# Input loads in the order of use, and the output norm as two VectorE operations a block, in an eight-core Mamba-2 layer

## The chip, the cores and the metric

One Trainium2 chip, eight cores, one program on all of them. Time is device time in microseconds (us) of the slowest core. Engines: TensorE (PE in the profile; PEld is its weight load), VectorE (DVE), ScalarE (ACT), GpSimd (POOL), and the sync engine (SP), which issues most transfers.

## The reference, cut to what matters

```python
xn = layernorm(x)                                  # x: 2 sequences x 4096 tokens x 256, fp32
z, xBC, dt = split(xn @ W_in, [512, 1280])         # 512 + 768 + 8 columns
dt  = softplus(dt + dt_bias)
xBC = silu(causal_conv(xBC, 4 taps) + conv_b)
x_, B, C = split(xBC, [512, 640])
y = ssd(x_ * dt, dt * -exp(A_log), B, C) + x_ * D  # state-space scan, 8 heads of 64, state 128
y = y * silu(z)
y = y * rsqrt(mean(y*y) + eps) * rms_w
h = xn + y @ W_out
attn = (h - mean(h)) * rsqrt(var(h) + eps) * ln_g + ln_b
ffn  = tanh(xn @ f1 @ f2 @ f3 + bias)
out  = x + attn + ffn
```

## The kernel before, in words

Each core produces 1024 tokens (8 blocks of 128) of one sequence, a quarter of it. To have the scan's state without talking to another core it also runs over the 3072 tokens before them (24 blocks). Blocks go in groups of three: groups 0 to 7 are the front, taken from the last block backwards, and only feed the state; groups 8 to 10 hold the core's own blocks 0 to 7.

For a group k: GpSimd and VectorE compute the statistics (`norm_stats`, `norm_sums`, `norm_variance`, `norm_scale`, `norm_shift`), ScalarE applies them (`norm_apply`), TensorE transposes (`transpose_x`), ScalarE and VectorE split the result into a high and a low part (`high_part`, `low_part`), so that three fp32r products stand for an fp32 one. `dt_project` and a chain of tiny GpSimd operations (`dt_sum` to `dt_end`, a series) give dt; `decay_exponents`, `sums` and `sums_out` the decays; `combine`, `run_on` and `weights_end` the weights of the tokens. For each of the channel tiles (128 channels; five in the front, six in own groups) TensorE projects into one of two banks (`conv_project`), ScalarE starts the convolution (`conv_in`), VectorE adds three taps (`tap`), ScalarE applies silu (`conv_silu`). A group's first convolution tile needs the three preceding columns (`halo`), which for group k of the front come from group k + 1: group 0's first tile waits for groups 0 and 1. `x_tokens`, `weigh_front` and `states` add each block to the state.

For an own block b: `exponents`, `decay`, `weigh`, `y_diag`, `y_off`, `scale_off`, `skip_x`, `add_skip`, `sum_y`, `apply_gate` (the multiplication with silu(z)), `square` and `rms_scale` (the factor rr of the RMS norm), `transpose_y`, `y_high`, `y_low`, `out_project`, `branch_project` and `branch` (tanh part), `add_input` (adds x + ln_b), and the output norm described below.

The three feed-forward weights are multiplied into one on the chip: `f_inner` (f2 x f3) stands on TensorE between `dt_project(0)` and `transpose_x(1, 0)`, in banks that the transposes use next; it needs all three weights.

Every engine has a queue in order, and the order in which the operations of different groups are interleaved is written out by hand as a list of calls for each engine. Engines meet by semaphores.

Loads before: the sync queue issues x of groups 0 and 1, the conv, B, C and dt columns of W_in (776 KB), x of group 2, the z columns, f1, f2, f3, W_out, rms_w, bias, D, ln_g, ln_b, and then x of group 3 and on. ScalarE issues seven small ones before its own first operation: conv_w, conv_b, dt_bias, A_log three times, the mask `valid`. x has a ring of three group buffers, and `load(k)` waits until group k - 3 is normalized.

Output norm before, for a block b: `last_h`, `last_stats`, `last_sums` on VectorE, `last_variance`, `last_scale` (pow, and minus the mean), `last_shift` on GpSimd, `last_apply` on ScalarE (scale and shift), `last_gain` (times ln_g) and `output` (plus ft, the sum of all the rest) on GpSimd; for block 7 the last two are `final_gain` and `final_output` on VectorE. `output` waits for `res_done`, which `add_input` sets, and for the store two blocks ago.

Of the kernel before, what the change touches and what calls it, by code (L numbers as in the profile page):

```python
# [10 lines left out]
ALU = mybir.AluOpType  # L11
# [30 lines left out]
ZC, CC, FC = 0, DI, DI + CONV  # L42
WC = FC + D
# [11 lines left out]
def log1p_coefficients():  # L55

    w = (1 - np.cos(np.pi * (np.arange(64) + 0.5) / 64)) / 18
    s = np.sqrt(w)
    fit = np.polynomial.Chebyshev.fit(w, 2 * np.arctanh(s) / s, LOG_TERMS - 1, domain=[0, 1 / 9])
    return [float(c) for c in fit.convert(kind=np.polynomial.Polynomial).coef]  # L60

# [39 lines left out]
def program(nc, x, valid, w_in, conv_w, conv_b, dt_bias, a_log, d_skip, rms_w, w_out, ln_g, ln_b,  # L101
            f1t, f2t, f3, f_bias, out):
# [4 lines left out]
    with ExitStack() as ctx:  # L107
# [6 lines left out]
        def sems(name, n):  # L114
# [5 lines left out]
            for n in ("conv0", "conv1", "zf_bank", "yd_bank", "tok0", "tok1", "small", "st_bank")]  # L120
# [13 lines left out]
        rmsw = sb("rmsw", [P, KI])  # L134
        cw = sb("cw", [P, CT, TAPS])
        cb = sb("cb", [P, CT])
        vld = sb("vld", [P, BB])
        dtb = sb("dtb", [P, H])
        a_neg = sb("a_neg", [P, SH])
        d_bc = sb("d_bc", [P, H])  # L140
# [82 lines left out]
        shift2 = sb("shift2", [P, OB])  # L223
# [4 lines left out]
        (l_conv, l_z, l_taps, l_alog, l_bias, l_valid, l_f, l_wo, l_rms, l_skip, l_fb, l_ln) = map(sem, (  # L228
            "l_conv", "l_z", "l_taps", "l_alog", "l_bias", "l_valid", "l_f", "l_wo", "l_rms", "l_skip", "l_fb", "l_ln"))
# [19 lines left out]
        (f_in_psum, ft_done, res_done, bias_done, final_hg, final_out, z_in_psum, gate_done, st2_done, mv2_done, ve2_done, rs2_done, shift2_done, hn_done, hg_done,  # L249
         out_done) = map(sem, (  # L250
             "f_in_psum", "ft_done", "res_done", "bias_done", "final_hg", "final_out", "z_in_psum", "gate_done", "st2_done", "mv2_done", "ve2_done", "rs2_done",
             "shift2_done", "hn_done", "hg_done", "out_done"))
# [29 lines left out]
        def _(sp):  # L282
            def load(k):
# [3 lines left out]
                n = blocks_of(k)  # L287
                sp.dma_start(xin[:, k % RING, 0:n], x_t[:, first_block(k):first_block(k) + n, :]).then_inc(x_loaded[k % RING], 16)

            def store(b):  # L290
                sp.wait_ge(*((out_done, b + 1) if b < OB - 1 else (final_out, 1)))
                sp.dma_start(out_t[:, b, :], obuf[:, b % 2]).then_inc(stored[b % 2], 16)

            w_rows = w_in.rearrange("(k p) n -> p k n", p=P)
# [5 lines left out]
            sp.dma_start(f1s, f1t.rearrange("(k p) n -> p k n", p=P)).then_inc(l_f, 16)  # L300
            sp.dma_start(f2s, f2t.rearrange("(k p) n -> p k n", p=P)).then_inc(l_f, 16)
            sp.dma_start(f3s, f3.rearrange("(k p) n -> p k n", p=P)).then_inc(l_f, 16)
# [7 lines left out]
            for k in range(RING, GROUPS):  # L310
                load(k)
# [6 lines left out]
        def _(pool):  # L318
# [88 lines left out]
            def dt_biased(k):  # L407
                n = blocks_of(k)
                v = vv[:, 0:n * H].rearrange("p (j h) -> p j h", h=H)
                if k == 0:  # L410
                    pool.wait_ge(l_bias, 16)
# [56 lines left out]
            def valid_dt(k):  # L468

                pool.wait_ge(soft, SOFT * k + 14)  # L470
                if k < KF:
                    if k == 0:
                        pool.wait_ge(l_valid, 16)
# [54 lines left out]
            def z_low():  # L528
                pool.wait_ge(h_z, 1)
                g.tensor_tensor(wl[:, :, ZC:ZC + DI], win[:, :, 0:DI], wh[:, :, ZC:ZC + DI].bitcast(F32), ALU.subtract).then_inc(r_z, 1)  # L530

            def c_low():
                at = CC + TC * P
                pool.wait_ge(h_z, 2)
                g.tensor_tensor(wl[:, :, at:at + P], win[:, :, DI + TC * P:DI + (TC + 1) * P], wh[:, :, at:at + P].bitcast(F32),
                                ALU.subtract).then_inc(r_z, 1)

            def out_weights():

                pool.wait_ge(l_wo, 16)  # L540
                pool.wait_ge(l_rms, 16)
# [1976 lines left out]
```

## Time and profile before

| | us |
|---|---|
| three runs, median (lowest to highest) | 248.63 (248.34 to 252.43) |
| the profiled execution, whole | 247.63 |
| its span on the slowest core (core 7) | 245.9 |
| spans of the eight cores | 241.8 to 245.9 |

| core 7 | busy us | share | instructions |
|---|---|---|---|
| TensorE | 214.1 | 87% | 1252 |
| VectorE | 189.9 | 77% | 399 |
| ScalarE | 183.4 | 75% | 347 |
| GpSimd | 182.2 | 74% | 437 |

The span runs from the first to the last instruction of a core. Matmuls are pipelined and their ends are modelled, so a busy TensorE is not TensorE at its peak. 8.48 MB are moved, most in the first 30 us. A share of the whole span is a mean over stages with different limits, so stretches are read by themselves.

### The profile page before, as it was taken

How to read it: one execution, taken by the hardware profiler on the slowest of the kernel's cores; microseconds unless marked ns; L12 is line 12 of the kernel's file. 1: busy time of each engine (PE TensorE's matmuls, PEld its weight loads, DVE VectorE, ACT ScalarE, POOL GpSimd, SP SyncE). 2: the span in 40 equal slices, each digit the busy share in tenths (PEclk: the TensorE clock that was granted, in tenths of full speed). 3: DMA queues.
4: the chain of work that ended last, by engine and by line, in shares of the span. 5: the costliest groups of instructions: out<-in, count | busy, mean ns of one | idle time of the engine just before them, and what ended most of it. 6: DMA issues, size and time to landing. Idle time of an engine off the chain costs nothing. (4 is left out here: it accounts for less than half of the span.)

```text
span 245.9 us, 4462 instructions; the slowest of 8 cores (241.8 to 245.9 us)
## 1 busy us (share of the span) xinstructions
PE 214.1 (87%) x1252; PEld 177.8 (72%) x1252; DVE 189.9 (77%) x399; ACT 183.4 (75%) x347; POOL 182.2 (74%) x437
## 2 busy tenths in 40 slices
PE   0246796899999999999989999989999999999980
PEld 0144695787887887887879877868897878786870
DVE  2052579999999999889986986988857986867753
ACT  0525469999999998989889987666897589865440
POOL 2107335675898785796976796796589999999994
PEclk9999999999999999999999999999999999999999
DMA  5678202210201000000000000000000000100101
GB/s 123 175 230 270 65 1 69 64 64 0 67 0 44 1 4 0 3 0 1 3 1 0 0 0 3 0 1 3 3 3 0 21 3 0 43 1 3 43 4 64
DMA packets 9564, 8.48 MB, mean 34 GB/s; under 512 B 2370, under 2 KB 9028, under 8 KB 9540
## 3 DMA queue, kind: packets, MB, share of 16 engines
q1 hardware_dynamic: 7892, 8.14, 10.6%
q10 hardware_dynamic: 1648, 0.04, 0.4%
q8 instruction: 11, 0.18, 0.3%
q14 instruction: 13, 0.11, 0.2%
HBM read 7.14 MB, written 1.05 MB: 33 GB/s over the span
## 5 line engine op out<-in xcount | busy, mean ns | idle before, releaser
L1047 DVE SCALAR_TENSOR_TENSOR u<-conv,cw,u 128x384 f32<-128x384 f32 (+1 forms) x174 | 102.3, 597 | 11.7 <-ACT u L1648 8.7
L2027 PE MATMUL conv<-xhl,wh 128*128 128x388 f32 (+1 forms) x232 | 66.6, 370 | 3.9 <-DVE u L1047 3.8
L2027 PEld LDWEIGHTS conv<-xhl,wh 128*128 128x128 f32 x232 | 40.7, 193 | 13.3 <-issue 12.6
L1648 ACT ACTIVATE u<-conv,cb,cw 128x384 f32<-128x384 f32 (+1 forms) x58 | 38.2, 659 | 6.5 <-PE conv L2027 6.1
L2027 PE MATMUL conv<-xhl,wl 128*128 128x388 f32 (+1 forms) x116 | 39.4, 340 | 0.0
L1661 ACT ACTIVATE xs<-u 128x768 f32<-128x768 f32 (+3 forms) x36 | 25.0, 703 | 1.8 <-issue 1.7
L517 POOL TENSOR_TENSOR xw<-xr,wts 128x512 f32<-128x512 f32 x24 | 24.9, 1047 | 0.3 <-issue 0.2
L2110 PE MATMUL st_bank<-xw,bt 128*128 128x512 f32 x48 | 23.9, 598 | 0.0
L2027 PEld LDWEIGHTS conv<-xhl,wl 128*128 128x128 f32 x116 | 22.4, 193 | 0.0
L2027 PE MATMUL zf_bank<-wh,xhl 128*128 128x512 f32 (+1 forms) x64 | 19.4, 355 | 0.0
L1595 ACT ACTIVATE xn<-xin,shift,rs 128x256 f32<-128x256 f32 x32 | 16.9, 595 | 2.2 <-POOL shift L371 2.2
L2037 PE MATMUL zf_bank<-ident,xn 128*128 128x128 f32 x37 | 7.4, 313 | 12.0 <-ACT xn L1595 10.4
L404 POOL TENSOR_TENSOR vv<-dtv 128x24 f32<-128x24 f32 (+1 forms) x11 | 2.8, 257 | 18.0 <-ACT dtv L1617 18.0
L2188 PEld LDWEIGHTS yd_bank<-xdt,mm 128*128 128x128 f32 x128 | 15.3, 192 | 1.1 <-issue 0.8
L1017 DVE TENSOR_TENSOR xhl<-zf_bank,xhl 128x384 fp32r<-128x384 f32 (+1 forms) x13 | 6.9, 529 | 11.7 <-ACT xhl L1610 11.7
L2188 PE MATMUL yd_bank<-xdt,mm 128*128 128x64 f32 x128 | 15.2, 272 | 0.4 <-DVE ytl L1172 0.4
L2037 PEld LDWEIGHTS zf_bank<-ident,xn 128*128 128x128 f32 x37 | 5.0, 160 | 13.8 <-ACT xn L1595 12.1
L1669 ACT ACTIVATE xr<-tok 128x512 f32<-128x512 f32 x24 | 14.1, 597 | 1.1 <-POOL xw L517 1.1
L1003 DVE BATCH_NORM_STATS2 st<-xin 128x6 f32<-128x256 f32 x32 | 11.4, 410 | 4.3 <-DMA xin<-in_x_dram 4.3
L1146 DVE TENSOR_TENSOR mm<-tok,btg 128x512 f32<-128x512 f32 x16 | 10.9, 681 | 4.4 <-ACT tok L1707 4.2
L1707 ACT ACTIVATE tok<-tok 128x512 f32<-128x512 f32 x16 | 9.4, 585 | 6.5 <-PE tok L2179 6.5
L2093 PE MATMUL tok<-ident,xs 128*128 128x128 f32 x96 | 13.8, 273 | 0.0
(194 smaller groups left out, 604.4 us busy)
## 6 DMA issues: line engine op xcount, KB each, us to landing
xin<-in_x_dram SPq DMA_DIRECT2D x10, 384.0 KB, 3.3
out_dram<-obuf SPq DMA_DIRECT2D x8, 128.0 KB, 1.7
lay<-in_w_in_dram SPq DMA_DIRECT2D x1, 776.0 KB, 10.0
lay<-in_w_in_dram SPq DMA_DIRECT2D x1, 512.0 KB, 15.4
mm<-in_w_out_dram SPq DMA_DIRECT2D x1, 512.0 KB, 12.7
lay<-in_f1t_dram SPq DMA_DIRECT2D x1, 256.0 KB, 13.9
lay<-in_f2t_dram SPq DMA_DIRECT2D x1, 256.0 KB, 12.4
lay<-in_f_dram SPq DMA_DIRECT2D x1, 256.0 KB, 13.0
```

Of the source, the lines that this page charges most:

```text
L517: g.tensor_tensor(heads(xw[:, at % RING]), heads(xr[:, n % 2]), per_head(wts[:, k % RING, j * H:(j + 1) * H]), ALU.mult)\
L1003: last = v.bn_stats(st1[:, j], xin[:, k % RING, j])
L1047: v.scalar_tensor_tensor(out=u[:, ct, 0:w], in0=conv_bank(k, ct)[:, at:at + w], scalar=cw[:, ct, t:t + 1], in1=u[:, ct, 0:w], op0=ALU.mult ...
L1595: last = s.activation(xn[:, k % RING, j], xin[:, k % RING, j], ACT.Identity, bias=shift1[:, j:j + 1], scale=rs1[:, j:j + 1])
L1648: s.activation(u[:, ct, 0:w], conv_bank(k, ct)[:, LEAD:LEAD + w], ACT.Identity, bias=cb[:, ct:ct + 1], scale=cw[:, ct, HALO:TAPS]).then_in ...
L1661: s.activation(xs[:, k % RING, cts, 0:w], u[:, cts, 0:w], ACT.Silu).then_inc(xs_done[part], 1)
L1669: s.activation(xr[:, n % 2], (tok0, tok1)[(S * k + j) % 2][:, :], ACT.Copy).then_inc(xc_done, 1)
L2027: last = mul(to, a, c, start=i == 0, stop=i == len(pairs) - 1)
L2037: last = tr(bank[:, tok(k, j)], xn[:, k % RING, j, kd * P:(kd + 1) * P], ident[:, :])
L2093: last = tr(bank[:, ct * P:(ct + 1) * P], xs[:, k % RING, ct, tok(k, j)], ident[:, :])
L2110: mul(st_bank[:, :], bt[:, k % 2, tok(k, j)], xw[:, at % RING], start=at == 0, stop=at == BB - 1).then_inc(st_in_psum, 1)
L2188: last = mul(yd_bank[:, cols], mm[:, b % 2, h], xdt[:, b % 2, cols], start=True, stop=True)
```

## The change

1. Loads. The host lays W_in out as B, dt, x, z, C columns, partition first. The sync queue issues x of group 0 as three transfers, W_in's B and dt columns (136 KB), the x columns in two parts (256 KB each), x of groups 1 and 2, f1, f2, f3, x of group 3, the z columns, the C columns, x of group 4, W_out, bias, ln_g, ln_b, x of group 5 and on. `conv_high` and `dt_split` wait for their own part.
2. conv_w, conv_b, valid, dt_bias, A_log (three copies), D and rms_w are one tensor of 98 columns, put together by the host; ScalarE issues it as one transfer.
3. The output norm. `last_apply`, the two shift operations, and GpSimd's `last_gain` and `output` go; so do `final_gain` and `final_output`. VectorE does (h - mean) * ln_g as one operation and (that) * rs + ft as another, for all eight blocks. GpSimd keeps the variance and the pow.
4. The written orders of all four engines are new. Among the moves: `decay_tables` first on GpSimd, `out_weights` from group 2 to before `valid_dt(0)`; VectorE's `norm_stats(1)` and `norm_stats(2)` ahead of `low_part(0, 1)`, its `decay_tables` from group 3 to 7 and `decay_signs` from group 4 to after group 8; `exp_a` on ScalarE behind `high_part(0, 0)`; at the end `y_diag(7)` ahead of `branch_project(6)`, and `y_high(7)` and `branch(7)` ahead of `square(7)`.

```diff
@@ sync queue
+                if k == 0:
+                    for j in range(n):
+                        sp.dma_start(xin[:, 0, j], x_t[:, first_block(0) + j, :]).then_inc(x_first[j], 16)
+                    return
...
+            def load_weights(at, w, done):
+                sp.dma_start(win[:, :, at:at + w], w_in[:, :, at:at + w]).then_inc(done, 16)
+
             load(0)
+            load_weights(WB, P + H, l_part[0])
+            load_weights(WX, 2 * P, l_part[1])
+            load_weights(WX + 2 * P, 2 * P, l_part[2])
             load(1)
-            sp.dma_start(win[:, :, DI:], w_rows[:, :, DI:]).then_inc(l_conv, 16)
             load(2)
-            sp.dma_start(win[:, :, 0:DI], w_rows[:, :, 0:DI]).then_inc(l_z, 16)
...
+            for s_, f_ in ((f1s, f1t), (f2s, f2t), (f3s, f3)):
+                sp.dma_start(s_, f_.rearrange("(k p) n -> p k n", p=P)).then_inc(l_f, 16)
+            load(3)
+            load_weights(WZ, DI, l_z)
+            load_weights(WT, P, l_c)
+            load(4)
             sp.dma_start(wo[:, :, :], w_out.rearrange("(k p) n -> p k n", p=P)).then_inc(l_wo, 16)
-            sp.dma_start(rmsw[:, :], rms_w).then_inc(l_rms, 16)
...
-            sp.dma_start(d_bc[:, :], d_skip.partition_broadcast(P)).then_inc(l_skip, 16)
@@ scalar, loads
             def small_loads():
-                act.dma_start(cw[:, :, :], conv_w.rearrange("(k p) n -> p k n", p=P)).then_inc(l_taps, 16)
-                act.dma_start(cb[:, :], conv_b).then_inc(l_taps, 16)
-                act.dma_start(dtb[:, :], dt_bias.partition_broadcast(P)).then_inc(l_bias, 16)
-                for j in range(S):
-                    act.dma_start(a_neg[:, j * H:(j + 1) * H], a_log.partition_broadcast(P)).then_inc(l_alog, 16)
-                act.dma_start(vld[:, :], valid).then_inc(l_valid, 16)
+                act.dma_start(smalls[:, :], small_in).then_inc(l_small, 16)
@@ gpsimd
-                g.tensor_tensor(shift2[:, b:b + 1], mv2[:, b, 0:1], minus_one[:, 0:1], ALU.mult).then_inc(rs2_done, 1)
-
-            def last_shift(b):
...
-            def last_gain(b):
-                pool.wait_ge(hn_done, b + 1)
-                g.tensor_tensor(hh[:, b % 2], hh[:, b % 2], lng[:, :], ALU.mult).then_inc(hg_done, 1)
-
-            def output(b):
...
-                g.tensor_tensor(obuf[:, b % 2], hh[:, b % 2], ft[:, b], ALU.add).then_inc(out_done, 1)
@@ vector
+            def last_gain(b):
+                if b == 0:
+                    dve.wait_ge(l_ln, 32)
+                dve.wait_ge(mv2_done, b + 1)
+                v.scalar_tensor_tensor(out=hh[:, b % 2], in0=hh[:, b % 2], scalar=mv2[:, b, 0:1], in1=lng[:, :],
+                                       op0=ALU.subtract, op1=ALU.mult).then_inc(hg_done, 1)
+
+            def output(b):
+                dve.wait_ge(hg_done, b + 1)
+                dve.wait_ge(rs2_done, b + 1)
+                dve.wait_ge(res_done, b + 1)
+                if b >= 2:
+                    dve.wait_ge(stored[b % 2], 16 * (b // 2))
+                v.scalar_tensor_tensor(out=obuf[:, b % 2], in0=hh[:, b % 2], scalar=rs2[:, b:b + 1], in1=ft[:, b],
+                                       op0=ALU.mult, op1=ALU.add).then_inc(out_done, 1)
@@ vector, the end of the order
             y_low(7)
+            last_gain(6)
+            output(5)
+            output(6)
             last_h(7)
             last_stats(7)
             last_sums(7)
-            final_gain()
-            final_output()
+            last_gain(7)
+            output(7)
```

## Rows read from the trace of the kernel before

The groups are numbered as the prediction comes to them; all are of core 7, the slowest, where no other core is named.

**Rows 1.** Busy time by stretch, core 7: us, engine busy (xinstructions), clock, DMA.

```profile
0.00:10.00 10.00, 0.00 (x0) 0.00 (x0) 1.39 (x6) 2.53 (x4) 3.04 (x18) 1.00 0.61 161
...
80.00:100.00 20.00, 19.45 (x118) 16.21 (x117) 19.06 (x42) 19.05 (x38) 14.64 (x47) 1.00 0.01 2
```

**Rows 2.** Waits: engine and line, releaser: us in total, times, longest.

```profile
POOL vv L404 <- ACT dtv L1617: 18.0, 7, 10.9
```

**Rows 3.** Timeline of 0 to 32 us: start, us, engine, line, operation [idle before].

```profile
2.41 4.07 ACTq L1560 DMA_DIRECT2D a_neg<-in_a_log_dram  x3
...
7.45 1.28 ACT L1595 ACT_TABLE_LOAD   x1 [7.45 <-issue]
...
13.09 1.07 DVE L1003 BATCH_NORM_STATS2 st<-xin 128x6 f32<-128x256 f32 x3
...
13.22 0.38 PE L2048 MATMUL small<-wdt,xhl 128*128 128x16 f32 x1 [1.29 <-DVE xhl L1017]
...
15.59 0.35 PE L2051 MATMUL small<-wdt,xhl 128*128 128x8 f32 x1
...
16.94 0.22 ACT L1565 ACTIVATE a_neg<-a_neg 128x24 f32<-128x24 f32 x1 [4.18 <-DMA a_neg<-in_a_log_dram]
...
20.48 2.08 PE L2117 MATMUL zf_bank<-lay 128*128 128x256 f32 x4 [4.54 <-DMA lay<-in_f_dram]
...
22.35 1.91 PE L2117 MATMUL yd_bank<-lay 128*128 128x256 f32 x4
...
24.79 0.36 ACT L1580 ACTIVATE lay<-zf_bank 128x256 f32<-128x256 f32 x1
...
31.78 0.62 DVE L1047 SCALAR_TENSOR_TENSOR u<-conv,cw,u 128x384 f32<-128x384 f32 x1 [0.73 <-ACT u L1648]
```

**Rows 4.** Core 2, by line: durations min/median/max ns, first and last start.

```profile
L2117 PE MATMUL zf_bank<-lay x4: 634/634/795, 19.5 to 20.9; 128*128 128x256 f32 x4
...
L1047 DVE SCALAR_TENSOR_TENSOR u<-conv,cw,u x174: 392/617/620, 28.8 to 212.7; 128x384 f32<-128x384 f32 x156, 128x256 f32<-128x256 f32 x18
```

**Rows 5.** Span and granted clock of the cores.

```profile
core 2: 241.8 us, clock 0.993
```

**Rows 6.** Busy time of 181 to 224 us, columns as in rows 1.

```profile
181.00:224.00 43.00, 42.34 (x272) 33.92 (x270) 33.71 (x67) 33.91 (x63) 41.93 (x73) 1.00 0.03 10
```

**Rows 7.** Chain of work that ended last: start, us, what.

```profile
219.77 1.03 POOL rs L612
...
240.67 0.19 DVE mv L1202
...
243.30 0.42 DVE obuf L1194
```

**Rows 8.** DMA issues: count, KB each, us from issue to landing.

```profile
lay<-in_w_in_dram SPq DMA_DIRECT2D x1, 776.0 KB, 10.0
...
lay<-in_f_dram SPq DMA_DIRECT2D x1, 256.0 KB, 13.0
```

**Rows 9.** Busy time of 2 to 20 us, columns as in rows 1.

```profile
2.00:20.00 18.00, 4.26 (x18) 3.77 (x18) 5.41 (x21) 5.96 (x13) 3.47 (x12) 1.00 0.72 208
```

**Rows 10.** Groups of instructions: xcount, busy us, mean ns, idle before.

```profile
L1661 ACT ACT_TABLE_LOAD x10 | 12.8, 1283 | 0.2
...
L628 POOL TENSOR_TENSOR obuf<-hh,ft 128x256 f32<-128x256 f32 x7 | 6.0, 865 | 0.0
...
L621 POOL TENSOR_TENSOR hh<-hh,lng 128x256 f32<-128x256 f32 x7 | 5.1, 731 | 0.0
...
L1180 DVE SCALAR_TENSOR_TENSOR hh<-tok,rr,xn 128x256 f32<-128x256 f32 x8 | 3.8, 476 | 2.6 <-PE tok L2027 2.4
```

**Rows 11.** VectorE's lines 1163 and 1168: durations min/median/max ns.

```profile
L1163 DVE TENSOR_TENSOR yg<-yd_bank,t x8: 682/692/693, 161.1 to 234.0; 128x512 f32<-128x512 f32 x8
...
L1168 DVE TENSOR_TENSOR yg<-yg,lay x8: 679/708/1427, 161.9 to 234.8; 128x512 f32<-128x512 f32 x8
```

**Rows 12.** Timeline of VectorE near 217 us.

```profile
217.64 0.18 DVE L1202 BATCH_NORM_AGGREGATE mv<-st 128x2 f32<-128x6 f32 x1
```

More of the change, by code:

```diff
@@ L873, in _ @@
             spread_rows(8)
+            valid_dt(8)
+            combine(8)
             dt_sum(9)
@@ L1257, in _ @@
             tap(1, 1, 1)
+            low_part(3, 1)
             tap(1, 1, 2)
@@ L1267, in _ @@
             tap(1, 3, 2)
-            low_part(4, 0)
+            norm_stats(7)
             tap(2, 4, 0)
@@ L1323, in _ @@
             tap(4, 1, 2)
+            norm_stats(9)
+            low_part(6, 1)
             tap(4, 2, 0)
-            low_part(6, 0)
-            low_part(6, 1)
+            norm_sums(9)
             tap(4, 2, 1)
@@ L1336, in _ @@
             tap(5, 4, 1)
-            low_part(7, 0)
             tap(5, 4, 2)
             low_part(7, 1)
+            norm_stats(10)
             tap(5, 0, 0)
+            norm_sums(10)
             tap(5, 0, 1)
@@ L1367, in _ @@
             tap(6, 2, 2)
+            low_part(8, 1)
             tap(6, 3, 0)
@@ L1428, in _ @@
+            first_state()
+            softplus_rc(9)
+            weigh(0, 0)
+            low_part(10, 1)
+            branch_bias_low()
             softplus_reciprocal(9)
-            scale_off(0)
             tap(9, 0, 0)
-            low_part(10, 1)
             tap(9, 0, 1)
             tap(9, 0, 2)
-            sum_y(0)
-            apply_gate(0)
-            x_times_dt(1)
-            weigh(1, 0)
+            weigh(0, 1)
+            scale_off(0)
+            x_times_dt(0)
             tap(9, 1, 0)
@@ L1439, in _ @@
             tap(9, 1, 1)
+            x_times_dt(1)
             tap(9, 1, 2)
+            new_state(0)
+            weigh(1, 0)
+            sum_y(0)
             tap(9, 2, 0)
             tap(9, 2, 1)
-            new_state(0)
+            apply_gate(0)
+            scale_off(1)
+            tap(9, 2, 2)
+            weigh(1, 1)
             y_low(0)
-            weigh(1, 1)
-            tap(9, 2, 2)
-            scale_off(1)
+            low_rows(9)
             tap(9, 3, 0)
-            low_rows(9)
+            tap(9, 3, 1)
@@ L1478, in _ @@
-            tap(10, 0, 0)
-            weigh(3, 1)
-            last_sums(1)
+            last_h(1)
+            softplus_rc(10)
+            last_stats(1)
+            last_gain(0)
+            weigh(3, 1)
+            output(0)
+            tap(10, 5, 2)
+            y_low(2)
             x_times_dt(3)
@@ L2432, in _ @@
             sums(10)
-            out_project(3)
+            branch_project(3)
+            own_x_tokens(5)
             y_diag(4)
@@ L2478, in core_inputs @@
     valid[:, BB - part * OB:] = 1.0
-    return {**a, "x": rows, "valid": valid}
+    wide = [np.tile(a[n][None, :], (P, times)) for n, times in (("dt_bias", 1), ("a_log", S), ("d_skip", 1))]
+    small = np.concatenate([a["conv_w"].reshape(CT, P, TAPS).transpose(1, 0, 2).reshape(P, CT * TAPS), a["conv_b"], valid,
+                            *wide, a["rms_w"]], 1)
+    z, xc, bc, cc, dt = np.split(a["w_in"], (DI, 2 * DI, 2 * DI + NS, DI + CONV), 1)
+    w_in = np.concatenate([bc, dt, xc, z, cc], 1).reshape(KD, P, -1).transpose(1, 0, 2)
+    rest = {n: a[n] for n in ("w_out", "ln_g", "ln_b", "f1t", "f2t", "f3", "f_bias")}
+    return {"x": rows, "small": small, "w_in": w_in, **rest}
 def kernel(**inputs):
```

1043 lines of the change are left out of this document (492 added, 551 removed).

## The prediction, made before the changed kernel was run

> **What bounds the kernel now.** I read the busy time by stretch first. In 0 to 10 us TensorE has done nothing and the other engines little, although the DMA engines are busy for six tenths of it; in 80 to 100 us VectorE, ScalarE and TensorE are all above 95% [rows 1]. So there is a start bound by data and by the order of the queues, then a long stretch of full engines, and an end that has to be looked at by itself.
>
> The wait table names the queue that suffers at the start: GpSimd waits 10.9 us in one piece for the dt values of ScalarE [rows 2]. The timeline shows why [rows 3]. ScalarE issues seven small loads; the three of A_log alone take 4.07 us, and the table load comes only at 7.45. Then it sits 4.18 us until A_log has landed, with two weight conversions, the dt copy and the norm of group 1 queued behind. TensorE waits 4.54 us for the last of the three feed-forward weights, and does its inner product at 20.48; only behind that are groups 1 and 2 transposed, and the first convolution tile reaches VectorE at 31.78.
>
> Does a late start cost the same at the end? The cores are an experiment of their own: core 2 starts its taps at 28.8 and needs 241.8, core 7, the slowest, starts them at 31.78 and needs 245.9 [rows 3 to 5]. From the first tap to the end that is 213.0 and 214.1 us. A microsecond at the start is a microsecond at the end.
>
> In 181 to 224 us TensorE is busy for 42.34 of 43 us and GpSimd for 41.93, VectorE for 33.71, ScalarE for 33.91 [rows 6]. The chain that ended last lies on GpSimd alone from 207.46 to 223.40 us (36 of its 80 pieces), the pow of a block's norm among them, and its last 3 us are the norm of block 7 [rows 7].
>
> **The start.** Three things go away: six of ScalarE's seven issues, the separate A_log load, and, ahead of the feed-forward weights, the 512 KB of z and the 128 KB of C. Before f_inner the sync queue now has 3 x 384 KB of x, 136 + 256 + 256 = 648 KB of input weights and 3 x 256 KB of feed-forward weights: 2568 KB, where it had 3 x 384 + 776 + 512 + 768 = 3208; all but the 776 are worked out from the shapes. The last of them was issued at 7.44 and took 13.0 us [rows 8]. Those 3208 had landed at 20.4 us, first data near 2.0: 174 KB a microsecond. So the last f weight lands at 2.0 + 2568/174 = 16.8. The smaller pieces, 544 B and 1 KB a row where the weights had 3104 and 2048, may lower that rate, the vanished small loads may raise it.
>
> A second path could end later. dt_project(0) stands ahead of f_inner on TensorE and needs low_part(0, 1), which VectorE now does behind norm_stats(2), so behind the third x load: (1152 + 648)/174 = 10.3, at 12.3. Then 1.1 of statistics, 0.3 of sums, 0.6 for the low part, and 2.7 for dt_project (13.22 to 15.94) [rows 3]: 17.0. The two paths meet within 0.2 us; I take 17.0 in place of 20.48. From there to the first tap core 7 takes 11.3 us and core 2 9.3 [rows 3, 4]. I take core 7's, less 0.5: its f_inner ends at 24.26 and ScalarE copies at 24.79 because it was normalizing group 2, which now is done before. First tap: 17.0 + 10.8 = 27.8. **Gain 4.0 us.** Bounds: 2.5, if the transfers run an eighth slower in small pieces; 6.5, at the 208 GB/s that all the loads together reached in 2 to 20 us [rows 9] (2568/208 = 12.3, lands at 14.3, x at 10.7, dt_project ends at 15.4) and part of core 2's shorter path. The norm of group 0 itself starts about 2 us sooner (no issues ahead of the table load), but the two paths above do not depend on that. GpSimd's decay_tables, now ahead of norm_variance(0), are eleven small operations; the 3.4 us in which GpSimd waits today for the first sums cover them, and even without that cover the 2 us just named would pay for most; I put them at nothing.
>
> **ScalarE.** It loses eight scale-and-shift operations. I counted its table loads by walking its order: a load whenever an Exp or Tanh follows a Silu or the reverse. The old order gives 29, which is what the trace has (ten in this row, nineteen in five others [rows 10]); the new order gives 27. At 1283 ns that is 2.6 us less on an engine that is off the final chain: counted at nothing, at most 1.3. In the trace the activation follows the load at once (7.45 + 1.28, next at 8.75). The Trainium skill, "ScalarE: Activation LUTs", section "What ACT_TABLE_LOAD costs", puts a drain of about 1.38 us behind each load; by it the two would be worth 5.3 us. The rows here show no such gap.
>
> **The output norm.** GpSimd loses per block two shift operations, the gain (731 ns) and the addition (865 ns) [rows 10], for block 7 only the two small ones. Within 181 to 224 us these are three gains, three additions and ten small operations of 0.19: 2.2 + 2.6 + 1.9 = 6.7, less overlap some 6.2 us. TensorE lies right under it: it is idle for 0.7 us there by its busy time, and modelled ends hide perhaps as much again. So at most 2.4 us come back, and I take 2.0. VectorE gains two operations a block. Their nearest row is the 128x256 operation of the same kind at 476 ns [rows 10]: sixteen make 7.6 us, less the 0.85 of the two that it did for block 7. In 181 to 224 us it has 9.3 us of slack [rows 6] for six of them, 2.9 us. But they have both inputs in SBUF, and rows show what that means beside a busy GpSimd: the gate multiplication with two SBUF inputs has 679/708/1427 ns, the sum with one input in PSUM 682/692/693 [rows 11]. The slowest lost 0.75 us, the middle one nothing to speak of; with some 0.1 for each of the six and one full loss I charge 0.8 us, which leaves 2.0 - 0.8. **Gain 1.2 us**, bounds 2.4 and -3.
>
> **The end.** After the sums of block 7 (240.86) come today two GpSimd operations, two shifts, ScalarE, and two on VectorE, to 243.72: 2.86 us [rows 7]. Now the gain runs beside GpSimd's variance and pow (0.2 + 0.6 and two hand-overs, 0.95), and one operation of 0.48 follows: 1.43. **Gain 1.4.** y_diag(7) also comes ahead of branch_project(6) and its 1.2 us; its inputs come from VectorE hardly sooner, so 0.4, bounds 0 and 1.2. The square of block 7, now behind y_high and branch on ScalarE, ends when out_project(7) does: nothing.
>
> **Sum.** 4.0 + 1.2 + 1.4 + 0.4 = 7.0 us off the profiled execution's 247.63 (span 245.9 and 1.7 around it): 240.6. The median of the runs shown is 1.0 above that execution: **241.6**, 2.8% less. A measurement tells about 2% from no change, so the line is 243.7.
>
> **Rivals.**
> The lock. If each of the sixteen new operations meets a GpSimd instruction that holds what it needs, it waits as the slowest gate multiplication did, 0.75 us: 12 us in all, 4.5 us in the full stretch, where slack is 9.3 less 2.9, but on in-order chains. Then GpSimd's relief buys nothing and 1.5 to 2 us more are lost: 241.6 + 1.2 + 1.7 = 244.5. For it: GpSimd is 97% busy there. Against: of eight gate multiplications the median is only 0.03 above the least. Chance 0.18. The Trainium skill, "SBUF — State Buffer", section "Who interferes with whom", says just this: a VectorE instruction with two SBUF inputs contends with a GpSimd one that reads SBUF, and the loser blocks entirely. The trace agrees, with 1427 beside 679.
> w_out early. out_weights moves on GpSimd from group 2 to before valid_dt(0). Its 512 KB are behind 3976 KB now: at 174 they land at 27.8, when GpSimd has just ended the series of group 0. A wait of 1.3 and its own 1.9 us would delay the first weights; if states(0, 0) felt it all, 244.8. Against: GpSimd has slack in these stages. Chance 0.09.
> A better start. The loads reach 208 and the way to the first tap is core 2's: 2.5 us more, 239. Chance 0.12.
> Slower. output(b) on VectorE now waits for rs2 and for GpSimd's residual sum, and taps, weigh and sum_y are queued behind it. Block 4 shows today's lag: sums at 217.82, pow ended at 220.80, 3.0 us [rows 7, 12]. If the outputs stand that close behind their sums, seven times 3.0 is 21 us of VectorE's time against 9.3 of slack: 241.6 + 1.2 + 21 - 9.3 = 254.5. It decides where the waits pass about 20 us, so only if all seven are placed badly. In the new order 0 to 13 operations of some 0.6 us stand between a block's gain and its output, which makes it unlikely. Chance 0.06.
>
> **How the numbers follow.** The forecast has 0.55 (its own range 239.5 to 243.5), the others as above. Faster by over 2%: 0.53 + 0.12 = 0.65; within 2%: 0.29, from the lock, w_out and a forecast's remainder; slower: 0.06. For 8 in 10: from 238.0 (the better start) to 246.0 (past the lock and w_out).
>
> **What would show it.** The last f weight used near 17 us, no wait of ScalarE for A_log, first tap of the slowest core near 28; 27 table loads; from first tap to the end about 211 us; GpSimd no longer alone in the chain of the last 40 us; last sums to last output 1.4 us; the new operations at 480 to 700 ns. I am wrong if VectorE sits waiting for rs2 or the residual sum, or if the third x load lands after 14 us.

## The result and the profile after

The changed kernel is slower: 251.66 us median of 20 runs (249.73 to 259.70) against 248.79 of the kernel before (20 runs). The ratio is 1.013, 95% interval [1.0103, 1.0156]: a loss of 1.3%, clear of noise and smaller than the 2% line of the prediction. The forecast was 241.6 and its range ended at 246.0. The profiled execution took 252.78 us. The ratios of this document compare executions in the chip's fast state alone; in a second, slower state, to which four of these 20 are counted, cores of one die show a lower clock and take longer.

Span and granted TensorE clock of each core of the changed kernel; before, they were 241.8 to 245.9 us at 0.979 to 0.998.

```profile
core 2: 245.8 us, clock 0.974
core 3: 244.3 us, clock 0.987
...
core 7: 251.1 us, clock 0.953
```

Core 7 is the slowest in both kernels; core 3 has the highest clock in the changed one. The gain of the start came. Timeline of core 7 (start, us, engine, line, operation, [idle before]), to be held against [rows 3]:

```profile
0.79 0.41 ACTq L1544 DMA_DIRECT2D smalls<-in_small_dram  x1
...
1.23 1.28 ACT L1579 ACT_TABLE_LOAD   x1 [1.23 <-PEq L2489]
...
11.81 1.08 DVE L974 BATCH_NORM_STATS2 st<-xin 128x6 f32<-128x256 f32 x3 [5.63 <-DMA xin<-in_x_dram]
...
15.94 0.38 PE L2019 MATMUL small<-wdt,xhl 128*128 128x16 f32 x1 [4.88 <-DVE xhl L988]
...
18.52 2.05 PE L2088 MATMUL zf_bank<-lay 128*128 128x256 f32 x4
...
26.96 2.45 DVE L1018 SCALAR_TENSOR_TENSOR u<-conv,smalls,u 128x384 f32<-128x384 f32 x4 [0.28 <-ACT u L1632]
```

The table load comes at 1.23 in place of 7.45, nothing waits for A_log, and the first tap is at 26.96 in place of 31.78: 4.8 us. The third feed-forward weight was issued at 7.23 and took 8.2 us, so it is there at 15.4, and nothing waits for it.

The loss shows in the busy time by stretch (columns as in [rows 1]; core 7):

```profile
80.00:100.00 20.00, 19.73 (x104) 15.78 (x103) 17.20 (x40) 18.31 (x36) 14.57 (x45) 0.91 0.00 1
140.00:160.00 20.00, 17.50 (x76) 14.00 (x74) 15.61 (x29) 9.74 (x21) 14.07 (x23) 0.74 0.00 0
181.00:224.00 43.00, 42.38 (x278) 34.40 (x276) 37.46 (x70) 27.29 (x54) 35.06 (x52) 1.00 0.03 10
```

The same middle stretch of the kernel before:

```profile
140.00:160.00 20.00, 19.93 (x116) 15.83 (x114) 16.66 (x31) 15.10 (x31) 15.74 (x28) 1.00 0.00 1
```

In 140 to 160 us TensorE did 76 matmuls where it had done 116, at a mean clock of 0.74. The timeline of core 3 there tells what happened; VectorE's table work stands in one piece:

```profile
140.09 1.85 POOL L605 TENSOR_TENSOR xin<-xin,lnb 128x768 f32<-128x768 f32 x1
140.28 0.14 DVE L1066 TENSOR_SCALAR sign<-is_low 128x1 f32<-128x1 f32 x1
140.34 2.01 DVE L1067 CAST left<-member 32x768 fp32r<-32x768 f32 x1
...
141.89 2.68 POOL L525 TENSOR_TENSOR xw<-xr,wts 128x512 f32<-128x512 f32 x2
...
142.38 1.28 DVE L1068 CAST left<-member 32x768 fp32r<-32x768 f32 x1
...
143.70 1.15 DVE L1069 TENSOR_SCALAR right<-owner 32x512 fp32r<-32x512 f32 x1
144.88 0.42 DVE L1071 TENSOR_SCALAR right<-owner 32x512 fp32r<-32x512 f32 x1
...
146.44 0.35 DVE L1098 SCALAR_TENSOR_TENSOR rows<-small,is_low,rows 120x128 fp32r<-120x128 f32 x1
...
146.93 0.30 PE L2142 MATMUL small<-ident,xs 128*128 128x128 f32 x1 [2.50 <-DVE rows L1098]
...
147.49 0.38 ACT L1687 ACTIVATE btg<-small 128x256 f32<-128x256 f32 x1 [3.68 <-PE small L2143]
```

From 140.28 to 146.4 VectorE does this and two small conversions of the bias, nothing else; behind it is queued `low_rows(8)` (L1098), which frees the bank that TensorE's next matmul writes. TensorE stands 2.5 us, ScalarE 3.7. Right behind that (from 147 to 149.4 us on) the granted clock falls from 2.4 to 1.2 GHz on every core, for 3.4 us on core 3, 6.8 on four cores and 10.2 on cores 0, 5 and 7. Before, the clock was at its high level all through this stretch.

The taps of VectorE, 174 a core, are good mile posts. Their start times in the traces give (us; "to tap 120" is counted from the first tap, "to tap 150" from tap 120, and "to the end" from tap 150 to the end of the span):

| kernel, core | first tap | to tap 120 | to tap 150 | to the end | span |
|---|---|---|---|---|---|
| before, 7 | 31.8 | 100.9 | 33.7 | 79.5 | 245.9 |
| after, 7 | 27.0 | 101.6 | 39.5 | 83.0 | 251.1 |
| before, 3 | 30.3 | 100.7 | 33.6 | 79.5 | 244.2 |
| after, 3 | 26.9 | 99.3 | 36.5 | 81.6 | 244.3 |

Core 7 gains 4.8 us to the first tap and loses 5.8 between taps 120 and 150 and 3.5 behind them. The two losses are in different places and were tested apart. The first grows with the low clock: the stretch between these taps took 36.5 us on core 3 (3.4 us at 1.2 GHz), 38.1 to 38.2 on the four cores with 6.8 us, and 39.5 to 39.6 on the three with 10.2. A part of the second is low clock too: cores 0, 5 and 7 have 3.4 us of it at 229 to 234 us and took 82.7 to 83.0 us behind tap 150, the other five, without it there, 81.3 to 81.6.

### The profile page after: what moved, and what is told of

It is laid out like the page before. It is cut to its first block, busy times and chain, and to the rows that moved or that the text cites. A ratio compares the mean times of both kernels' runs of the same rounds, so it can differ in the third digit from the quotient of the medians.

```text
span 251.1 us, 4440 instructions; the slowest of 8 cores (244.3 to 251.1 us)
## 1 busy us (share of the span) xinstructions
PE 220.5 (88%) x1252; PEld 182.7 (73%) x1252; DVE 200.0 (80%) x413; ACT 176.9 (70%) x337; POOL 170.5 (68%) x407
## 4 chain that ended last, share of the span: by engine, by line
PE 45%; DVE 19%; ACT 11%; POOL 10%; issue 9%; DMA 3%; SPq 1%; POOLq 0%; ACTq 0%; DVEq 0%
PE conv L1998 11%; DVE u L1018 10%; PE zf_bank L1998 6%; PE tok L1998 4%; PE yd_bank L2159 3%; DMA xin<-in_x_dram 3%; PE st_bank L2081 3%; PE tok L2064 2%; ACT u L1632 2%; PE st_bank L2166 2%; PE st_bank L2172 2%; DVE st L974 2%; ACT xs L1645 2%; POOL qq L455 2%; DVE xhl L988 1%
## 5 line engine op out<-in xcount | busy, mean ns | idle before, releaser
L1018 DVE SCALAR_TENSOR_TENSOR u<-conv,smalls,u 128x384 f32<-128x384 f32 (+1 forms) x174 | 103.2, 597 | 13.6 <-ACT u L1632 10.0
L1998 PEld LDWEIGHTS conv<-xhl,wh 128*128 128x128 f32 x232 | 41.4, 197 | 11.7 <-issue 10.9
L1632 ACT ACTIVATE u<-conv,smalls 128x384 f32<-128x384 f32 (+1 forms) x58 | 38.2, 659 | 6.6 <-PE conv L1998 6.2
L525 POOL TENSOR_TENSOR xw<-xr,wts 128x512 f32<-128x512 f32 x24 | 25.5, 1069 | 6.2 <-ACT xr L1653 6.1
L2081 PE MATMUL st_bank<-xw,bt 128*128 128x512 f32 x48 | 25.5, 627 | 0.0
L974 DVE BATCH_NORM_STATS2 st<-xin 128x6 f32<-128x256 f32 x32 | 11.7, 414 | 10.2 <-DMA xin<-in_x_dram 10.2
L2008 PE MATMUL zf_bank<-ident,xn 128*128 128x128 f32 x37 | 7.1, 304 | 10.2 <-ACT xn L1579 9.5
L593 POOL TENSOR_TENSOR t<-t,xd 128x512 f32<-128x512 f32 x8 | 10.6, 1320 | 6.6 <-DVE t L1125 6.6
L2064 PE MATMUL tok<-ident,xs 128*128 128x128 f32 x96 | 14.7, 286 | 0.0
L2064 PEld LDWEIGHTS tok<-ident,xs 128*128 128x128 f32 x96 | 12.3, 149 | 2.1 <-issue 1.3
L588 POOL TENSOR_TENSOR xd<-xr,smalls 128x512 f32<-128x512 f32 x8 | 8.6, 1077 | 7.3 <-ACT xr L1680 7.3
L2019 PE MATMUL small<-wdt,xhl 128*128 128x16 f32 x32 | 9.2, 287 | 4.9 <-DVE xhl L988 4.9
```

The costliest lines, as they stand in the source:

```text
L525: g.tensor_tensor(heads(xw[:, at % RING]), heads(xr[:, n % 2]), per_head(wts[:, k % RING, j * H:(j + 1) * H]), ALU.mult)\
L593: g.tensor_tensor(t1[:, b % 2], t1[:, b % 2], xd[:, b % 2], ALU.add).then_inc(ty_done, 1)
L974: last = v.bn_stats(st1[:, j], xin[:, k % RING, j])
L1018: v.scalar_tensor_tensor(out=u[:, ct, 0:w], in0=conv_bank(k, ct)[:, at:at + w], scalar=cw[:, ct, t:t + 1], in1=u[:, ct, 0:w], op0=ALU.mult ...
L1632: s.activation(u[:, ct, 0:w], conv_bank(k, ct)[:, LEAD:LEAD + w], ACT.Identity, bias=cb[:, ct:ct + 1], scale=cw[:, ct, HALO:TAPS]).then_in ...
L1998: last = mul(to, a, c, start=i == 0, stop=i == len(pairs) - 1)
```

## The experiments

The theories on record: A, the late piece of table work is the main loss; B, the new orders lose here and there; C, the norm on VectorE loses; D, a later bound would eat the start's gain anyway. Each ratio is against runs of the kernel before on the same chip, whose medians there were 249.3 to 249.8 us. Differences between two changed kernels are of their medians, which were not all taken on one chip.

**e1: after, tables early.**
```
 tap(3, 2, 2)  + decay_tables()     (was behind tap(7, 4, 2))
 tap(4, 3, 0)  + decay_signs()      (was behind tap(8, 3, 2))
 tap(8, 4, 2)  + decay_owners()     (was behind decay_signs())
```


> The changed kernel with one thing undone: VectorE makes the decay tables, signs and owners again at the places that they have in the kernel before (in groups 3, 4 and 8 of the convolution), not in group 7 and in one piece at 140 us. Theory A (the late block of table work is the main loss: TensorE stands for 2.5 us behind it on core 3, and its granted clock is low right afterwards): TensorE has no idle stretch over 1 us at 138 to 150, the low stretch at 147 goes, and the median falls from 251.7 to about 248 (246.5 to 249). Theory B (the orders as a whole lose the gain of the start, here and there): at most 1 us, 250.5 to 251.7. Theory C (the output norm on VectorE loses it, after 185 us): no change, 251.7.

245.95 us, ratio 0.9866 [0.9824, 0.9908]: 5.7 us under the changed kernel, more than A asked for. One move of thirteen VectorE operations turned 1.3% slower into 1.3% faster. No low clock near 147, and 140 to 160 us is full again (core 7):

```profile
140.00:160.00 20.00, 19.68 (x113) 15.65 (x112) 18.86 (x32) 14.98 (x30) 17.25 (x30) 1.00 0.00 0
```

**e2: before, new loads alone.**
```
 loads, w_in layout, table of small inputs: as changed
 all orders, output norm: as before
```


> Only the new loads (the six weight and input transfers in the order of use, one table of small inputs, x of group 0 in parts): every engine's order and the output norm are those of the kernel before. The first tap should come about as early as in the changed kernel, 27 to 28.5 us on the slowest core. Theories A, B and C all expect the gain to last to the end: 4 us under the kernel before, 244 to 246. Theory D (something behind the start, a transfer or an engine's own total, sets the end whatever the start does): 248 to 249, as before. If ScalarE's old order of copies meets the new order of transfers badly, the first tap says so, at over 29 us.

245.55 us, 0.9846 [0.9809, 0.9882]. First taps 28.4 to 29.7, later than the 27 to 28.5 expected of the slowest core: the old orders use the new loads less well. From the first tap to the end core 3 needs 213.4 us, and 213.9 before: the gain of the start goes through to the end, and D falls.

**e3: before, new norm alone.**
```
 POOL, ACT: - last_shift, last_gain, output, last_apply
 DVE: + last_gain(b), output(b) for eight blocks (nothing else moved)
```


> Only the new output norm: last_gain and output as two VectorE operations, with the loads and all other orders of the kernel before; the 16 operations stand in VectorE's order where GpSimd's had about stood in time. Theories A and B: 1 to 2 us under the kernel before, 247 to 248, from the shorter end, as the prediction had it. Theory C: 10 us more work on VectorE in the last 60 us is paid in part, 250 to 252.

253.63 us, 1.0171 [1.0116, 1.0225]. The loss is the one that C forecast, and larger than its 250 to 252; A's and B's 247 to 248 are missed by some 6. A part is my placement: one output waits long for its residual sum. VectorE's waits, core 7 (us in total, times, longest):

```profile
DVE obuf L973 <- POOL ft L604: 2.8, 1, 2.8
```

**e5: loads and norm, orders of before.**
```
 e2 + the norm of e3, same places
```


> New loads and new output norm together, with the orders of the kernel before (the changed kernel without its new orders). Theories A and B: both gains, 5 to 6 us under the kernel before, 242.5 to 244.5. Theory C: the gain of the start less the norm's cost, 246 to 248. Theory D: 248 to 250.

250.75 us, 1.0058 [1.0029, 1.0088]: the norm costs 5.2 us over e2, and eats the start's gain even in the old orders. That is above C's 246 to 248 as well; the time alone lies nearest to D's 248 to 250, and e2 rules D out.

**e4: before, tables late.**
```
 decay_tables() behind tap(7, 4, 2); decay_signs(), decay_owners() behind tap(8, 3, 2)
```


> The reverse of e1: the kernel before with only VectorE's table work moved to where the change has it (tables in group 7, signs and owners in one piece at the end of group 8). Theory A (that piece stands at a point where TensorE has nothing else to do, and costs its stall and a low granted clock): slower than before by 3 to 6 us, 252 to 255, a TensorE idle stretch over 1.5 us near 145 and a low clock right behind. If the late piece hurts only in the changed kernel's orders of the other engines: 248.5 to 250.

250.31 us, 1.0063 [1.0018, 1.0108]: a loss of 1.6 us by the ratio, between the two branches: A expected 3 to 6, the other branch a median of at most 250. The profiled execution was a long one, 254.96 us (its core 3 began its taps only at 38.1), but the stretch between taps 120 and 150 is the same on all eight cores, 35.0 to 35.1 us. The same piece costs a TensorE stall of only 0.5 us here and no low clock behind it. VectorE was idle for 1.95 us just ahead of it in the kernel before (146.2 on core 3, the wait for ScalarE's rows); the changed orders had no such idle time there. So the price of the piece depends on what VectorE has free in front of it. It also depends on GpSimd beside it: the first cast took 0.94 us here and 2.01 in the changed kernel.

**e6: after, the late table work spread.**
```
 decay_signs() cut in five, one each behind tap(7,0,2), (7,1,2), (7,2,2), (7,3,2), (8,4,2)
 decay_owners() behind tap(8,5,2)
```


> The changed kernel with the same late table work, but not in one piece: its seven operations stand singly between the taps of groups 7 and 8. The total of VectorE's work and the group in which it does it stay those of the change. If the burst is the cost: no stall, no low clock near 147, and as fast as with the tables early or faster, 243 to 246 (e1 gave 245.95, and lost some 3 us between the taps 30 and 75, where its early tables stand). If the work costs its own time wherever VectorE is full (some 6 us in groups 7 and 8): 248 to 250.

249.77 us, 1.0045 [1.0005, 1.0086], inside the second branch. The stall did not vanish, it came earlier (core 3: 1.92 us at 135.3, waiting for a tap), with a low clock behind it on six cores. One 128x6 operation that takes 0.22 to 0.26 us elsewhere took 2.42 there, for as long as a GpSimd operation lasted:

```profile
132.75 2.42 DVE L1080 TENSOR_SCALAR inner<-member,sign 128x6 f32<-128x6 f32 x1
132.77 2.38 POOL L554 TENSOR_TENSOR wol<-mm,woh 128x1024 fp32r<-128x1024 f32 x1
```

So the price is not that of the burst alone. That groups 7 and 8 have no room for this work in any form is not shown: the stall is shorter than the 2.2 us that this one operation lost beside GpSimd.

**e12: after, one line moved.**
```
+low_rows(8)
 decay_signs()
 decay_owners()
 branch_bias()
-low_rows(8)
```


> The changed kernel with one line moved: low_rows(8), for which TensorE stands 2.5 us and ScalarE 3.7 us, is done ahead of the table work in place of behind it. If the price of the piece is what is queued behind it: the TensorE stall at 144 to 147 falls under 1 us, and the median to 248 to 250. If the next user (GpSimd's spreading, which needs the tables too) only takes over the stall a little later: 251 to 252, with a TensorE stall of 2 us at 147 to 150.

248.19 us, 0.9985 [0.9946, 1.0023]: 3.5 us less than the changed kernel by one line, the median in the first branch. The stall it forecast under 1 us was not: TensorE now waits for GpSimd's spreading, which needs the tables (core 3):

```profile
147.40 1.03 POOL L565 TENSOR_TENSOR right<-rows,own 56x512 fp32r<-56x512 f32 x1 [3.14 <-DVE fb L1084]
...
150.04 0.61 PE L2149 MATMUL tok<-never,ident_b 128*128 128x512 bf16 x1 [2.61 <-POOL left L570]
```

The low stretch is 3.4 us on all cores in place of up to 10.2, and that is most of what this line bought on the slowest core: core 3, with 3.4 in both kernels, ends at 244.3 in both.

**e13: after, tables in the idle time of the start.**
```
 norm_sums(0)   + decay_tables()
 norm_stats(3)  + decay_signs(), decay_owners()
```


> The changed kernel with VectorE's table work in its idle time of the start: tables behind the sums of group 0 (5.6 us idle there until x of group 1 lands), signs and owners behind the statistics of group 3 (5.6 us idle until ScalarE has group 1). If the price is the place alone, the tables cost nothing now: taps 30 to 75 in 36.8 us as in the changed kernel, taps 120 to 150 in 32.5 as in e1, the whole 2 us under e1 (245.95), 243 to 244.5. If the start pays (GpSimd blocked, first tap after 28): 245 to 246.

243.93 us, 0.9798 [0.9742, 0.9853], the fastest of all and 7.7 us under the changed kernel. Core 3:

```profile
17.34 0.54 DVE L1067 CAST left<-member 32x768 fp32r<-32x768 f32 x1
17.91 0.55 DVE L1068 CAST left<-member 32x768 fp32r<-32x768 f32 x1
18.49 0.42 DVE L1069 TENSOR_SCALAR right<-owner 32x512 fp32r<-32x512 f32 x1
18.94 0.42 DVE L1071 TENSOR_SCALAR right<-owner 32x512 fp32r<-32x512 f32 x1
...
22.53 0.56 DVE L988 TENSOR_TENSOR xhl<-zf_bank,xhl 128x384 fp32r<-128x384 f32 x1 [2.76 <-ACT xhl L1594]
```

Behind the tables VectorE is still idle for 2.76 us: they cost nothing there. Each stretch came out as forecast (table below).

**e9: e1 without seven gain operations** (the output of blocks 0 to 6 lacks the mean and the gain).
```
 DVE: - last_gain(0) ... last_gain(6)
```


> e1 with the first of the two new VectorE operations (subtract the mean, multiply by the gain) left out for blocks 0 to 6; the second one stays, so those seven blocks of the output lack the mean and the gain. It takes seven operations of 0.54 us on average, 3.8 us, from VectorE between 185 and 235 us, and adds nothing anywhere. If VectorE's time in that stretch is on the path that sets the end: 2.5 to 4 us off e1's 245.95, 242 to 243.5. If VectorE has room for it, as the prediction reckoned with its 9.3 us of idle time: 245.5 to 246.

244.30 us, 0.9807 [0.9763, 0.9851]: 1.65 us under e1, between the two branches: 3.8 us less work, some 0.4 us of time for each of them. The few times of the two kernels overlap, but the traces agree: behind tap 150 the cores without a late low clock need 81.4 to 81.6 us in e1 and 79.8 to 79.9 in e9.

**e11: e2 with idle VectorE work.**
```
+v.scalar_tensor_tensor(out=spare, in0=lng, scalar=nhalf, in1=lnb, ...)   x14
```


> e2 (new loads, old orders, old norm on ScalarE and GpSimd) with fourteen additional VectorE operations of the size and kind of the new norm's, on spare data, at the places where e5 has the real ones; nothing waits for them and they wait for nothing of another engine. e5 minus e2 is 5.2 us. If that is VectorE's time itself: 4 to 5.5 us over e2, 249.5 to 251. If it is the waits of the real operations for GpSimd's pow and residual sum, or their longer way: at most 1.5 us, 245.5 to 247.

249.84 us, 1.0016 [0.9987, 1.0044]: 4.3 us over e2, with nobody waiting for these operations. So the price is there without any wait for pow and residual. On core 7 (busy, mean ns) they took

```profile
L1029 DVE SCALAR_TENSOR_TENSOR spare<-lng,nhalf,lnb 128x256 f32<-128x256 f32 x14 | 10.0, 716 | 0.0
```

so again 0.4 us of time for each us of work. One part may run through GpSimd, which is full here: 26 of its operations (`t`, `ft`, `xd`, `hh` on core 3, from 181 us on) took 25.0 us in e2 and 26.5 in e11. In e9 GpSimd has room, and the price is the same. Busy time of core 3 in 181 to 224 us, e2:

```profile
181.00:224.00 43.00, 42.33 (x268) 33.44 (x268) 33.43 (x64) 31.76 (x62) 41.93 (x71) 1.00 0.03 10
```

and e11:

```profile
181.00:224.00 43.00, 41.83 (x264) 32.78 (x263) 38.33 (x71) 32.43 (x62) 41.94 (x70) 1.00 0.03 10
```

VectorE is at 33.43 of 43 us and looks free; 4.9 more and TensorE falls behind: from 181 us on it is idle for 1.3 us in e2, 3.5 in e11 and 5.7 in e5 (core 3).

**e7, e15, e8, e14, e10: other mixtures.**
```
 e7:  e1 up to the sums of group 8, from there norm and orders of before
 e15: e7, tables in the start as in e13
 e8:  e2, two operations for block 7 alone
 e14: e8, tables in the start
 e10: e8, orders of the change up to the first taps of group 0
```


> e1 with the output norm of the kernel before and, from the sums of group 8 on, its orders; up to there the loads and orders of the change, with the tables early. e3 and e5 put the price of the two VectorE operations a block at 4 to 5 us in the old orders; in e1 the stretch from tap 150 to the last tap is 53.3 us, where the old norm has 50.4. If that difference is the norm's: 245.95 - 3 = 243, and 50.4 us in this stretch. If the new orders of the tail had made the norm free: 246 or more.

> e7 (start and middle of the change, old norm and old orders from the sums of group 8; 245.74) with the table work in the start. Taps 30 to 75 lose the 2.2 us that e1 and e7 paid there: 243 to 244. If the old norm is worth something over e13's new one, this is the fastest of the three; if the junction of the orders (34.9 us in taps 120 to 150 against 32.5) takes it, e13 is.

> e2 (new loads, all orders of before, 245.55) with the two-operation form for block 7 alone, where VectorE has nothing else left to do; blocks 0 to 6 keep ScalarE's and GpSimd's. Shortening of the end without the cost in the full stretch: 2.86 us from the last sums to the end of the last addition become 1.4 to 1.7, so 244.2. If something else ends as late: 245.5.

> e8 (new loads, orders of before, two operations for block 7 alone; 245.35) with the table work in VectorE's idle time of the start as in e13. e4 showed taps 30 to 75 shorter by 0.6 us without the tables in groups 3 and 4: 244.5 to 245 if that is all, 243 if the full stretch gets back VectorE's whole 5 us in part. If the price is only place and the old places had slack: 245.3.

> A candidate: the new loads, the change's orders only up to the first taps of group 0, from there the orders of the kernel before with its norm for blocks 0 to 6 and the two operations for block 7. Against e8 (245.35, first tap 28.4 to 29.8) the first tap comes at 26 to 27.5, as in the changed kernel. If that carries to the end: 242.5 to 243.5. If the two orders meet badly at the junction (TensorE idle, a low granted clock in 33 to 43): 244.5 to 246.

e7: 245.74, 0.9878 [0.9818, 0.9937]; e15: 244.51, 0.9827 [0.9772, 0.9882]; e8: 245.35, 0.9864 [0.9817, 0.9910]; e14: 245.25, 0.9860 [0.9815, 0.9905]; e10: 247.89, 0.9954 [0.9920, 0.9988]. e7 missed its 243: the old tail took 1.9 to 3.2 us from the stretch behind tap 150 (79.5 against 81.4 to 82.7), but the junction lengthened the one ahead of it by 2.4. e14 shows that the old places of the tables were nearly free in the old orders. e15 missed its 243 to 244 by half a us, by the same junction (34.9 us), so e13 is the faster. e8 fell to the branch in which something else ends as late (245.5). e10 is above both of its branches (242.5 to 243.5, 244.5 to 246): it lost 5 us at its junction (17 us from tap 0 to 15 on core 3, where the changed kernel has 12.5), with a low clock from 33 to 40 us.

e8 gained 0.5 us behind tap 150, not 1.2 or more. Its last addition took 1.02 us, beside GpSimd's addition of block 6, not the 0.48 it has alone (core 3):

```profile
238.66 1.02 DVE L1020 SCALAR_TENSOR_TENSOR obuf<-hh,rs,ft 128x256 f32<-128x256 f32 x1 [0.50 <-POOL rs L621]
238.69 0.72 POOL L640 TENSOR_TENSOR obuf<-hh,ft 128x256 f32<-128x256 f32 x1
```

The stretches of core 3:

| kernel | first tap | to tap 120 | to tap 150 | to the end | span |
|---|---|---|---|---|---|
| e1 | 27.2 | 101.3 | 32.5 | 82.7 | 243.7 |
| e2 | 29.4 | 100.2 | 33.7 | 79.5 | 242.8 |
| e3 | 31.3 | 99.9 | 33.7 | 83.5 | 248.4 |
| e4 | 38.1 | 100.6 | 35.0 | 79.5 | 253.2 |
| e5 | 29.4 | 101.2 | 33.6 | 84.4 | 248.7 |
| e6 | 27.2 | 100.5 | 34.8 | 82.9 | 245.3 |
| e7 | 27.1 | 100.8 | 34.9 | 79.5 | 242.3 |
| e8 | 29.4 | 100.1 | 33.6 | 79.0 | 242.2 |
| e9 | 27.6 | 100.8 | 32.5 | 79.8 | 240.7 |
| e10 | 26.5 | 105.1 | 33.6 | 79.0 | 244.3 |
| e11 | 29.2 | 101.1 | 33.6 | 82.9 | 246.9 |
| e12 | 27.1 | 99.4 | 36.1 | 81.6 | 244.3 |
| e13 | 26.1 | 99.0 | 32.5 | 81.3 | 238.9 |
| e14 | 30.5 | 99.2 | 33.6 | 78.9 | 242.3 |
| e15 | 26.9 | 99.1 | 34.9 | 79.5 | 240.3 |

Every trace ends with a few us of low clock. In e1, e5 and e6 core 3 has one more late stretch of it, between 224 and 243 us, which lengthens its last column. Over all cores this stretch tells the two norms apart. None of the 64 cores in the eight traces with the old norm has it (before, e2, e4, e7, e8, e10, e14, e15). With the new norm, or with e11's added work, some cores of every trace but e12's have it, one (e1) to six (e6) of eight, and need 0.7 to 1.9 us longer behind tap 150 than the others of their trace. So a part of the norm's price on the slowest core is low clock. In e5 against e2 the cores without it lose 4.0 us behind tap 150 (79.5 to 83.5), those with it 4.9 to 5.2.

## Why the prediction was wrong

The forecast was wrong by 10.1 us, and two things account for most of it. From the first tap to the end core 7 took 224.1 us, where the prediction had about 211.

**A part of the change without a price.** The change lists the move of VectorE's `decay_tables` and `decay_signs` to groups 7 and 8; none of the prediction's parts has a sentence on it, so it stood at nothing without a reason. The prediction costed GpSimd's decay_tables and ScalarE's order, and passed over VectorE's. e13 gives its price: 7.7 us of median (8.2 by the two ratios). Between taps 120 and 150 it is 4.0 us on core 3 (36.5 against 32.5), with the 2.5 us stall and 3.4 us of low clock, and 7.0 on cores 5 and 7 (39.5), with the same stall and 10.2 us of low clock. The trace of before could have warned: it has these operations, and in 80 to 100 us VectorE at 95% [rows 1]; the question who is queued behind them in the new place was not put.

**The output norm.** The step that failed is "In 181 to 224 us it has 9.3 us of slack [rows 6] for six of them". The slack was there by the sum ([rows 6]: 33.71 of 43) and not where it was needed: added work on VectorE costs 0.4 us per us (e9, e11), as TensorE comes to wait. That this is because the two take turns in order, with little room in each turn, fits the traces and was not tested by itself. In the forecast the norm, with the end, gave 3.0 us. Behind tap 150 the two kernels differ by it and by the orders of the tail: 79.5 became 81.3 in e13 on core 3, a loss of 1.8, and 83.1 on the four cores with the late low clock. In the old orders it cost 5.2 (e5 against e2). My bound of -3 stood in the text and not in the forecast. GpSimd's relief was real, 41.93 to 35.06 us in that stretch, and the last chain now runs mostly over TensorE, as forecast; it bought little: GpSimd stood alone in the last chain, yet TensorE was busy for 42.34 of the 43 us.

**Orders that gained.** Theory B falls for the stretch ahead of the tail. From the first tap to tap 150 core 3 needs 134.3 us before and 133.8 in e1, with the tables at their old places in both; with the tables in the start it needs 132.8 in the old orders (e14) and 131.5 in the new (e13). The forecast had no term for this either. In e13 it makes up for a good part of what the norm fell short, and e13 ends 2.3 us above 241.6.

**The start: the way right, the gain a little small.** First tap of core 7 at 26.96, forecast 27.8; gain 4.8, forecast 4.0 (2.5 to 6.5). The last f weight was there at 15.4, forecast 16.8. The second path was the later one: x of group 1, behind the weights in the queue, was used only at 11.81, so the statistics of both groups stood between it and the low part where the forecast had those of group 2; dt_project ran from 15.94 and f_inner came at 18.52, not 17.0; the way from there to the first tap was 8.4 us, not 10.8. Two terms were off by 1.5 and 2.4 in opposite directions, so that the sum came within 0.9 us is in part luck. "A microsecond at the start is a microsecond at the end" held in e2.

**ScalarE.** 27 table loads of 1283 ns (9, 5, 4, 4, 4 and 1 at six lines), as counted.

**The end.** Last sums of block 7 end at 247.32, the last addition at 248.84: 1.52 us, forecast 1.43, before 2.86. Timeline of core 7:

```profile
247.14 0.18 DVE L1176 BATCH_NORM_AGGREGATE mv<-st 128x2 f32<-128x6 f32 x1
247.36 0.51 DVE L1158 SCALAR_TENSOR_TENSOR hh<-hh,mv,lng 128x256 f32<-128x256 f32 x1
...
248.36 0.48 DVE L1167 SCALAR_TENSOR_TENSOR obuf<-hh,rs,ft 128x256 f32<-128x256 f32 x1 [0.50 <-POOL rs L620]
```

**The rivals.** The lock (VectorE operations held up beside GpSimd's) was half right. For the new operations it is about what was charged, some 0.1 us each; groups of core 7 (busy, mean ns):

```profile
L1167 DVE SCALAR_TENSOR_TENSOR obuf<-hh,rs,ft 128x256 f32<-128x256 f32 x8 | 5.3, 659 | 0.7 <-POOL rs L620 0.5 <-DVE hh L1158 0.2
L1158 DVE SCALAR_TENSOR_TENSOR hh<-hh,mv,lng 128x256 f32<-128x256 f32 x8 | 4.2, 537 | 0.0
```

Against a least time of 0.48 that is 1.9 us over sixteen operations, not 12. The lock struck where the prediction had no price for it: the four longest table operations took 4.86 us in the changed kernel and 1.93 in e13. That difference of 2.9 us is more than TensorE's stall of 2.5. An estimate from the rows of core 3: without it `low_rows(8)` would have started at 143.5 in place of 146.44, a quarter of a us after ScalarE's `rows` were ready (142.98 + 0.27) and before TensorE ran dry at 144.4. So the late place and the lock together made the stall, and no run separates them: e12 freed the operations of the lock (2.13 us for the four), but there GpSimd waited for the tables in VectorE's place. "Slower", by waits for rs2, did not happen: VectorE waits 0.5 us for it in all. The time went the way of this rival, by 1.3%, from another cause. w_out early cannot be seen: the way to tap 120 is not longer on core 3.

The granted clock was not reckoned with. What in the changed kernel lies under the low stretches at 34 to 43 us (seven cores), at 86 to 91 us (cores 0 and 7) and at 229 to 234 us (cores 0, 5 and 7) was not tried; before, three cores had one between 90 and 96. Nor is it settled how much of the 1.8 us behind tap 150 in e13 is the norm and how much the order of the tail: no run has the old norm in the new tail.

## What to carry to other kernels

Price every instruction that a change moves, the constants too: thirteen table operations were the most expensive part of a change about loads and a norm. Ask of each new place what the engine has free in front of it, who is queued behind it, and what GpSimd does beside it; the same operations cost nothing in the idle time of the start, 1.6 us at the end of group 8 in the old orders and 7.7 in the new. The idle share of an engine that alternates with a full TensorE is not slack: over a fifth idle, and added work still cost 0.4 us per us.

## What the runs showed of the hardware

A VectorE operation beside GpSimd can take many times its own time. The 32x768 cast took 0.54 us in the start and 2.01 beside GpSimd's 128x768 and 128x512 operations at 140 us; the second one 0.55 and 1.28, the 32x512 scaling 0.42 and 1.15, a 128x6 one 0.22 and 2.42 (e6). The Trainium skill, "SBUF — State Buffer", section "Who interferes with whom", counts casts and operations with a scalar among the operations that can take the port pair which VectorE shares with GpSimd, one of the two then blocking fully; these rows agree.

The granted clock often fell behind TensorE's stalls, not in them: after 2.5 us idle at 144.4 it went to 1.2 GHz at 149.4 on core 3, after 2.6 idle at 147.4 (e12) at 149.7, after 1.9 at 135.3 (e6) at 137 to 140 on six cores of eight, and on cores 3 and 7, with the same stall, not at all; after 0.5 (e4) nowhere. Not every low stretch has such a stall in front of it: those of cores 0 and 7 of the changed kernel at 86 and 87 us, and of core 3 before at 90, follow at least 10 us in which TensorE was never idle for over 0.25 us at a time; the late one of core 7, at 231 us, follows two gaps of 0.7, which core 3 had too, without a low stretch. The low stretches were 3.4, 6.8 or 10.2 us long, and differ between cores of one run: over the 160 spans of the 20 runs of the changed kernel, cores at a mean clock of 0.99 needed 244.1 us, at 0.97 246.8, at 0.95 250.3. The time is that of the slowest core, and between taps 120 and 150 core 7 lost 7.0 us against e13, nearly three times the stall of 2.5 us.
